# Halving the last pixel tile of the first 1x1 convolution in an eight-core deformable-convolution block

## The chip, the cores and the metric

One Trainium2 chip, all 8 cores. Each core computes half of the rows of one of four images, with its own weights in SBUF and its own scratch table in device memory. The metric is device microseconds of the slowest core.

## The reference

Two bottleneck layers, one behind the other, on `x` of 4 x 1024 x 64 x 64 in float32. What the change touches lies in the first one:

```python
out = relu(frozen_bn(conv2d(x, w1), g1, b1, m1, v1))     # 1x1, 1024 -> 256 channels
offset = conv2d(out, w_off, pad=1, bias=b_off)           # 3x3, 256 -> 18
out = deform_conv3x3(out, offset, w2, pad=1, dil=1)      # nine bilinear samples per pixel, 256 -> 256
out = relu(frozen_bn(out, g2, b2, m2, v2))
x = relu(frozen_bn(conv2d(out, w3), g3, b3, m3, v3) + x) # 1x1, 256 -> 1024
```

The second layer multiplies `x` by a block mask, runs a grouped 1x1, a grouped 3x3 and a grouped 1x1 (four groups, masks between them), adds the residual and takes a relu. The sample positions of `deform_conv3x3` can lie anywhere in the image, so each core computes the first 1x1 for all 64 rows of its image, and only then samples from it.

## The kernel before, in words

Every core has four phases, which overlap where their data allow it.

The first 1x1 goes in eight tiles of eight image rows (512 pixels, `PIX`), `N_A = 8` steps `n`, in the order `ORDER`, so that step 7 is the tile of rows 24 to 31. One step takes the 1024 input channels in eight chunks `k` (`KC`). For each chunk ScalarE writes the rounded high part (`x_high_part`, L727, tile `x_hi`), VectorE the low rest (`x_low_part`, L896, tile `x_lo`), and TensorE multiplies three products for each of the two output halves `m` (L520 to L522): 48 matmuls of 512 columns for a step. `x_hi` and `x_lo` are rings of five chunks (`XR`), so ScalarE runs at most five chunks ahead. The sums of even and odd steps lie in two pairs of PSUM banks (`psA`, `psD`).

When a step is done, ScalarE activates its two sums (`mid_relu`, L737, tiles `mid` or `window`). In ScalarE's order this stands in the next step ahead of its chunk 2. TensorE turns the result from channels by pixels to pixels by channels with eight transposes into the two banks `psV` (`turn_mid`, L471), in the next step behind chunk 3. ScalarE copies the two banks to `pixels` (`pixels_copy`, L746), in the next step ahead of chunk 6. SyncE stores `pixels` to the table in device memory with four DMAs of 256 KB (`store_pixels`, L368): two halves of 64 partitions (the two image rows of a 128-pixel tile), each to two places `dy`, as every table cell holds a pixel and the one below it. `pixels` has two buffers, `n % 2`; each has a semaphore `table_stored`. Behind the last step no next step hides these: the two relus, the eight transposes, the two copies and the four stores of step 7 follow each other.

The offset convolution (`offconv`, L493) of six blocks of rows, its turning (`turn_offs`, L504) and the positions (`positions` on VectorE) need `mid` of neighbouring rows. Block 0 goes after step 2. Blocks 1 to 4 stand in TensorE's order behind `turn_mid(N_A - 1)`.

The sampling begins on GpSimd: it waits until both `table_stored` semaphores hold all stores of all steps, then issues 153 indirect DMAs (L452), each of which gathers the four corners of 128 samples (a table entry of 4 KB for each sample) into one of seven `corners` buffers. For each tap ScalarE weighs the first corner (`weigh`, L787), VectorE adds the others (L1033), TensorE turns and sums (L552, `psV`) and multiplies by `w2` (L572 to L574, `psD`). The rest of layer one and all of layer two is spread between the taps of later blocks, and SyncE stores the output.

What orders the work around the change is the written order of each engine, and semaphores: `x_high`, `x_low`, `chunk_done` (64 chunks), `mid_ready` (two for each step), `turned`, `pixels_ready` (two for each step), `table_stored`. SyncE's queue holds the loads of `x`, the stores and the weights in one hand-written order, with the stores of steps 5 to 7 last.

## Time and profile before

| what | us |
|---|---|
| median of 3 timed runs | 468.5 |
| lowest and highest of them | 465.21, 496.23 |
| the profiled execution, its own time | 462.75 |
| span of its slowest core (core 4) | 460.8 |
| spans of the eight cores | 455.3 to 460.8 |
| granted clock, mean of core 4 | 0.980 |

The span goes from the first to the last instruction of one core. The profiled execution's own time is 1.95 us longer than the span of its slowest core, for what lies around it. All times of rows are microseconds from the start of the span. A granted clock of 1.00 is 2.4 GHz, and 0.50 is 1.2 GHz.

### The profile page before, as it was taken

To read this page: it belongs to the slowest core of one execution; us is meant where nothing else is said; L and a number is where in the kernel's file an instruction comes from. 1 tells how busy PE (TensorE), PEld (TensorE's weight loads), DVE (VectorE), ACT (ScalarE), POOL (GpSimd) and SP (SyncE) were. 2 spreads that over 40 slices of the span, in tenths; PEclk is the share of its full clock that TensorE was granted. 3 is DMA by queue.
4 is the path that set the end of the run, shared out by engine and by line. 5 is a ranking of instruction groups with operands and counts; after the bars stand their busy time and mean duration, and the time that the engine had idled before them with its cause. 6 is when DMAs were issued, how large, how long until landed. Compare 5 with 4: busy or idle time off the path is not lost.

```text
span 460.8 us, 7816 instructions; the slowest of 8 cores (455.3 to 460.8 us)
## 1 busy us (share of the span) xinstructions
PE 417.0 (90%) x2745; PEld 324.9 (71%) x2745; DVE 337.5 (73%) x771; ACT 265.0 (58%) x585; POOL 158.4 (34%) x165
## 2 busy tenths in 40 slices
PE   2799999999848677699989999999999999999994
PEld 1577678787316566599778986798768876796652
DVE  2575474643148978689799999899988888899454
ACT  2464455454316545668566675877676665665443
POOL 1000000000055566457555555464544444330000
PEclk9999999999988979899999999999999999999999
DMA  7999979997579979998999999999998899972205
GB/s 206 313 332 299 303 220 289 278 236 204 128 214 317 300 233 297 296 315 281 304 289 321 279 307 293 329 309 290 274 300 267 215 265 299 319 236 88 77 24 204
DMA packets 48979, 119.26 MB, mean 259 GB/s; under 512 B 5259, under 2 KB 19979, under 8 KB 48940
## 3 DMA queue, kind: packets, MB, share of 16 engines
q0 software_dynamic: 22400, 81.27, 58.0%
q1 hardware_dynamic: 26108, 36.44, 26.1%
q10 hardware_dynamic: 432, 1.05, 0.7%
q8 instruction: 21, 0.34, 0.3%
q14 instruction: 18, 0.15, 0.2%
HBM read 101.44 MB, written 17.31 MB: 258 GB/s over the span
## 4 chain that ended last, share of the span: by engine, by line
PE 69%; DVE 10%; SPq 9%; issue 5%; ACT 4%; DMA 3%; ACTq 0%; DVEq 0%
PE psV L552 11%; PE psD L572 8%; PE psR L636 8%; PE psD L573 7%; PE psD L574 7%; DVE val L1033 4%; PE psA L595 4%; PE psA L596 3%; PE psA L600 3%; SPq L350 3%; PE psR L619 3%; DMA corner_table<-pixels 3%; SPq L368 2%; PE psA L672 2%; PE psD L520 2%
## 5 line engine op out<-in xcount | busy, mean ns | idle before, releaser
L452 POOL DMA_INDIRECT corners<-corner_table,samples x153 | 153.3, 1002 | 188.8 <-DVE val L1033 94.7
L1033 DVE SCALAR_TENSOR_TENSOR val<-corners,samples,val 128x256 f32<-128x256 f32 (+1 forms) x360 | 150.7, 478 | 17.4 <-issue 13.7
L787 ACT ACTIVATE val<-corners,samples 128x256 f32<-128x256 f32 (+1 forms) x252 | 110.9, 499 | 48.1 <-DMA corners<-corner_table,samples 35.5
L572 PE MATMUL psD<-valT_hi,w_hi 128*128 128x384 f32 (+2 forms) x216 | 79.8, 369 | 15.9 <-DVE valT_lo L1040 15.9
L552 PE MATMUL psV<-const_sb,val 128*128 128x128 f32 (+1 forms) x504 | 77.4, 278 | 7.2 <-DVE val L1033 7.1
L800 ACT ACTIVATE valT_hi<-psV 128x384 fp32r<-128x384 f32 (+2 forms) x108 | 49.5, 458 | 56.7 <-PE psV L552 47.6
L552 PEld LDWEIGHTS psV<-const_sb,val 128*128 128x128 f32 (+1 forms) x504 | 62.8, 144 | 15.0 <-issue 10.3
L896 DVE TENSOR_TENSOR x_lo<-y,x_hi 128x512 fp32r<-128x512 f32 x64 | 41.6, 687 | 41.9 <-ACT x_hi L727 41.7
L574 PE MATMUL psD<-valT_lo,w_hi 128*128 128x384 f32 (+2 forms) x216 | 71.2, 330 | 0.0
L573 PE MATMUL psD<-valT_hi,w_lo 128*128 128x384 f32 (+2 forms) x216 | 71.2, 330 | 0.0
L1040 DVE TENSOR_TENSOR valT_lo<-psV,valT_hi 128x384 fp32r<-128x384 f32 (+2 forms) x108 | 54.4, 519 | 16.3 <-ACT valT_hi L800 12.7
L572 PEld LDWEIGHTS psD<-valT_hi,w_hi 128*128 128x128 f32 x216 | 41.4, 192 | 33.8 <-DVE valT_lo L1040 22.8
L727 ACT ACTIVATE x_hi<-y 128x512 fp32r<-128x512 f32 x64 | 35.6, 628 | 13.3 <-DMA y<-in_x 13.3
L573 PEld LDWEIGHTS psD<-valT_hi,w_lo 128*128 128x128 f32 x216 | 41.7, 193 | 0.0
L574 PEld LDWEIGHTS psD<-valT_lo,w_hi 128*128 128x128 f32 x216 | 41.5, 192 | 0.0
L520 PE MATMUL psA<-x_hi,w_hi 128*128 128x512 f32 x64 | 26.7, 417 | 11.6 <-DVE x_lo L896 11.3
L636 PE MATMUL psR<-ga,gw_sb 64*64 64x320 f32 (+1 forms) x432 | 35.7, 463 | 0.4 <-DVE ga L1094 0.4
L595 PE MATMUL psA<-def_hi,w_hi 128*128 128x384 f32 (+2 forms) x96 | 33.2, 350 | 0.0
L596 PE MATMUL psA<-def_hi,w_lo 128*128 128x384 f32 (+2 forms) x96 | 30.5, 323 | 0.0
L825 ACT ACTIVATE y<-y,bn_shift 128x384 f32<-128x384 f32 (+2 forms) x48 | 26.4, 582 | 6.1 <-DVE y L1062 6.1
L1062 DVE SCALAR_TENSOR_TENSOR y<-psA,bn_scale,y 128x384 f32<-128x384 f32 (+2 forms) x48 | 26.8, 576 | 3.8 <-PE psA L600 3.6
L520 PE MATMUL psD<-x_hi,w_hi 128*128 128x512 f32 x64 | 26.3, 411 | 0.7 <-DVE x_lo L896 0.3
(110 smaller groups left out, 510.8 us busy)
## 6 DMA issues: line engine op xcount, KB each, us to landing
y<-in_x SPq DMA_DIRECT2D x15, 1024.0 KB, 15.2
corner_table<-pixels SPq DMA_DIRECT2D x32, 256.0 KB, 6.6
out<-y SPq DMA_DIRECT2D x12, 384.0 KB
out<-y SPq DMA_DIRECT2D x12, 320.0 KB
raw<-in_w POOLq DMA_DIRECT2D x6, 512.0 KB, 8.5
corners<-corner_table,samples POOLq DMA_INDIRECT x153
y<-in_x SPq DMA_DIRECT2D x3, 256.0 KB, 7.5
gw_sb<-in_gw SPq DMA_DIRECT2D x1, 576.0 KB, 10.1
```

Source lines behind the costliest of these rows:

```text
L452: nc.gpsimd.indirect_dma_start(corners[0:parts, n % GS, :], None, cells, bass.IndirectOffsetOnAxis(ap=index.bitcast(U32), axis=0),).then_i ...
L520: pe.matmul(banks[m][:], w1_hi[:, k, chunk], hi, start=k == 0, stop=False)
L552: mm = pe.matmul(psV[m][:, t * P:t * P + parts], val[0:parts, g % 2, sum_of(t, corner), m * P:(m + 1) * P], ident[0:parts, 0:parts], is_tr ...
L572: pe.matmul(psD[o][:, 0:px], w2_hi[:, m, k, chunk], hi, start=k == 0 and m == 0, stop=False)
L573: pe.matmul(psD[o][:, 0:px], w2_lo[:, m, k, chunk], hi, start=False, stop=False)
L574: mm = pe.matmul(psD[o][:, 0:px], w2_hi[:, m, k, chunk], lo, start=False, stop=last)
L595: pe.matmul(ps, w3_hi[:, k, chunk], hi[:, k, 0:px], start=k == 0, stop=False)
L636: mm = pe.matmul(rows_of(psR[half][to:to + 64, 0:rows * IMG]), gw2_sb[part, slot, j, :], ga[part, e % 2, slot, above + ky:above + ky + row ...
L787: nc.scalar.activation(val[0:parts, g % 2, sum_of(t, corner), :], corners[0:parts, n % GS, corner * CMID:(corner + 1) * CMID], ACT.Copy, s ...
L800: nc.scalar.activation(valT_hi[:, m, 0:px], psV[m][:, 0:px], ACT.Copy).then_inc(valT_ready, 1)
L1033: v.scalar_tensor_tensor(total, corners[0:parts, slot, corner * CMID:(corner + 1) * CMID], sample(h, corner, t, k)[0:parts], total, ALU.mu ...
L1040: v.tensor_tensor(valT_lo[:, m, 0:px], psV[m][:, 0:px], valT_hi[:, m, 0:px].bitcast(F32), ALU.subtract).then_inc(valT_rest, 1)
```

## The change

Step 7 (`END`) is run twice, as two halves of 256 pixels (`HALVES`, `span`, `width`): 16 chunks of 256 columns, so 96 matmuls of half the width, 16 high parts on ScalarE and 16 low parts on VectorE. The first half sums in `psD`, the second in `psA` (`conv1_banks`). The relus, the turn, the copy and the stores of the first half stand where those of a former step stand, inside of the second half: relus ahead of its chunk 2, four transposes behind its chunk 3, one copy ahead of its chunk 6. Behind the second half follow two relus of 256 columns, four transposes, one copy and its stores. The stores of step 7 become eight DMAs of two 128-pixel tiles each (128 KB): four for the first half on SyncE, and for the second half two on SyncE and two on ScalarE's queue. `mid_ready` gets two more counts (`ALL_MID`), and offset block 2, which uses a bank of `psA`, waits for all of them.

```diff
+END = N_A - 1
+HALVES = lambda n: range(2) if n == END else range(1)
+CHUNK_NO = lambda n, k, half: KC * (n + half) + k
+HALF_PX = PIX // 2
+span = lambda n, half: slice(half * HALF_PX, (half + 1) * HALF_PX) if n == END else slice(0, PIX)
+width = lambda n: HALF_PX if n == END else PIX
+ALL_MID = 2 * N_A + 2
...
+        conv1_banks = lambda n, half: ps_conv1[(n + half) % 2]
...
+        def stored_rows(row, par, tiles, half, dy):
+
+            first_slot = row + half + 1 - dy
+            rows = table[first_slot:first_slot + 2 * len(tiles)].rearrange("(t two) c e -> two c t e", two=2)[0]
+            return rows[:, :, dy * CMID:(dy + 1) * CMID], pixels[64 * half:64 * half + 64, par, tiles[0]:tiles[-1] + 1]
...
-        STORES = [4 if ORDER[n] else 5 for n in range(N_A)]
+        STORES = [8 if n == END else 4 if ORDER[n] else 5 for n in range(N_A)]
...
-            def store_pixels(n):
-
-                sp.wait_ge(pixels_ready, 2 * n + 2)
+            def store_pixels(n, tiles=range(TILES), halves=range(2)):
+
+                sp.wait_ge(pixels_ready, 2 * n + tiles[-1] // 2 + 1)
...
-            for n in range(5, N_A):
-                store_pixels(n)
+            store_pixels(5)
+            store_pixels(6)
+            store_pixels(END, range(0, 2))
+            store_pixels(END, range(2, TILES), [0])
...
-                pe.wait_ge(mid_ready, 2 * (max(STEP_OF[t] for t in tiles) + 1))
+                newest = max(STEP_OF[t] for t in tiles)
+                pe.wait_ge(mid_ready, ALL_MID if newest == END or b == 2 else 2 * (newest + 1))
...
+                for half in HALVES(n):
+                    banks, px = conv1_banks(n, half), width(n)
+                    if n >= 2:
+                        pe.wait_ge(mid_ready, 2 * (n + half - 1))
+                    for k in range(KC):
+                        c = CHUNK_NO(n, k, half)
...
+                            hi, lo = x_hi[:, c % XR, 0:px], x_lo[:, c % XR, 0:px]
+                            pe.matmul(banks[m][:, 0:px], w1_hi[:, k, chunk], hi, start=k == 0, stop=False)
+                            pe.matmul(banks[m][:, 0:px], w1_lo[:, k, chunk], hi, start=False, stop=False)
+                            mm = pe.matmul(banks[m][:, 0:px], w1_hi[:, k, chunk], lo, start=False, stop=k == KC - 1)
+                        mm.then_inc(chunk_done, 1)
+                        if n >= 1 and k == 3 and half == 0:
+                            turn_mid(n - 1)
+                        if k == 3 and half == 1:
+                            turn_mid(END, 0)
...
-            turn_mid(N_A - 1)
+            turn_mid(END, 1)
...
+                        if n and k == 2:
+                            for m in range(MC):
+                                if half == 0:
+                                    mid_relu(n - 1, m)
+                                else:
+                                    mid_relu(END, m)
+                        if n and k == 6:
+                            if half == 0:
+                                pixels_copy(n - 1, 0)
+                                pixels_copy(n - 1, 1)
+                            else:
+                                pixels_copy(END, 0)
...
+                        x_high_part(n, k, half)
+            for m in range(MC):
+                mid_relu(END, m, 1)
+            pixels_copy(END, 1)
+
+            act.wait_ge(pixels_ready, 2 * N_A)
+            for dy in range(2):
+                to, px = stored_rows(ROWS * ORDER[END] + 4, END % 2, range(2, TILES), 1, dy)
+                act.dma_start(to, px).then_inc(table_stored[END % 2], 16)
             for b in range(1, 4):
                 offs_copy(b)
...
-                for k in range(KC):
+                for half, k in ((half, k) for half in HALVES(n) for k in range(KC)):
...
-                    x_low_part(n, k)
+                    x_low_part(n, k, half)
```

## Rows read from the trace of the kernel before

**Rows 1.** The list of cores: span and mean granted clock of core 4.

```profile
core 4: 460.8 us, clock 0.980
```

**Rows 2.** The page, parts 1 and 4: TensorE's share, and the chain.

```profile
PE 417.0 (90%) x2745; PEld 324.9 (71%) x2745; DVE 337.5 (73%) x771; ACT 265.0 (58%) x585; POOL 158.4 (34%) x165
...
PE 69%; DVE 10%; SPq 9%; issue 5%; ACT 4%; DMA 3%; ACTq 0%; DVEq 0%
```

**Rows 3.** Timeline, 100 to 142 us: start, length, engine, line, count, idle before.

```profile
103.12 0.39 PE L520 MATMUL psD<-x_hi,w_hi 128*128 128x512 f32 x1
103.32 1.45 ACT L737 ACTIVATE window<-psA,bn_shift,bn_scale 128x512 f32<-128x512 f32 x2 [2.73 <-PE psA L522]
...
115.45 1.45 ACT L737 ACTIVATE window<-psD,bn_shift,bn_scale 128x512 f32<-128x512 f32 x2 [3.77 <-PE psD L522]
116.95 1.09 PE L471 MATMUL psV<-const_sb,window 128*128 128x128 f32 x8 [1.54 <-ACT window L737]
117.65 1.08 ACT L746 ACTIVATE pixels<-psV 128x512 f32<-128x512 f32 x2 [0.75 <-PE psV L471]
...
118.85 3.46 SPq L368 DMA_DIRECT2D corner_table<-pixels  x4
...
126.52 1.03 POOL L452 DMA_INDIRECT corners<-corner_table,samples  x1 [55.60 <-DVE scratch L948]
...
131.56 0.55 PE L504 MATMUL psR<-const_sb,offs 128*128 128x128 f32 x3
...
135.70 1.30 ACT L787 ACTIVATE val<-corners,samples 128x256 f32<-128x256 f32 x3 [5.77 <-DMA corners<-corner_table,samples]
...
138.53 2.64 PE L552 MATMUL psV<-const_sb,val 128*128 128x128 f32 x10 [6.42 <-DVE val L1033]
```

**Rows 4.** SyncE's first two stores of step 7, and its last: timelines.

```profile
118.85 1.24 SPq L368 DMA_DIRECT2D corner_table<-pixels  x2
...
121.00 1.31 SPq L368 DMA_DIRECT2D corner_table<-pixels  x1
```

**Rows 5.** DMA, 119.4 to 125.4 us: GB/s in 40 slices, and the issues.

```profile
GB/s 0 0 0 0 61 225 177 177 198 212 171 171 212 191 191 191 212 184 171 191 184 143 164 212 300 300 307 280 253 239 253 191 198 198 191 191 205 164 82 0
...
corner_table<-pixels SPq DMA_DIRECT2D x4, 256.0 KB, 4.2
```

**Rows 6.** Tile corner_table, 117.5 to 127 us: from issue to landing.

```profile
DMA to landing us min/median/max: 3.1/4.2/4.6
```

**Rows 7.** Chain of waits, 100 to 110 us: start, length, what.

```profile
104.77 0.53 ACT x_hi L727
...
105.32 0.70 DVE x_lo L896
...
106.07 0.50 PE psD L520
...
109.09 0.87 PE psV L471 x8
```

**Rows 8.** Timeline of TensorE, 403 to 405 us: six matmuls of 256 columns.

```profile
403.75 0.28 PE L572 MATMUL psD<-valT_hi,w_hi 128*128 128x256 f32 x1
...
404.47 0.49 PE L552 MATMUL psV<-const_sb,val 128*128 128x128 f32 x3
```

**Rows 9.** Groups by line and shape: count, busy us, mean ns of one.

```profile
L746 ACT ACTIVATE pixels<-psV 128x512 f32<-128x512 f32 x16 | 8.7, 595 | 20.9 <-PE psV L471 20.9
...
L811 ACT ACTIVATE deformed<-psD,bn_shift,bn_scale 128x256 f32<-128x256 f32 x2 | 1.0, 562 | 2.6 <-PE psD L574 2.6
...
L1048 DVE TENSOR_TENSOR def_lo<-deformed,def_hi 128x256 fp32r<-128x256 f32 x2 | 0.8, 420 | 1.6 <-ACT def_hi L820 1.6
L820 ACT ACTIVATE def_hi<-deformed 128x256 fp32r<-128x256 f32 x2 | 0.7, 412 | 0.0
```

**Rows 10.** Windows: busy of PE, PEld, DVE, ACT, POOL, then clock, DMA share, GB/s.

```profile
132.10:138.50 6.40, 0.01 (x1) 0.01 (x1) 2.10 (x6) 1.88 (x5) 2.32 (x3) 0.71 0.99 293
138.50:141.20 2.70, 2.67 (x14) 1.96 (x18) 1.58 (x5) 0.91 (x3) 1.93 (x2) 0.50 0.94 291
```

More of the change, by code:

```diff
@@ L356, in load_x_again @@
                 sp.dma_start(x_of(n)[:, 4 * i:4 * i + 4], x[n, :, 4 * i:4 * i + 4]).then_inc(x_in[n % 4][i], 16)
-            def store_pixels(n):
-                sp.wait_ge(pixels_ready, 2 * n + 2)
+            def store_pixels(n, tiles=range(TILES), halves=range(2)):
+                sp.wait_ge(pixels_ready, 2 * n + tiles[-1] // 2 + 1)
                 sp.sem_inc(sp_waits, 1)
-                i0, par = ROWS * ORDER[n], n % 2
-                for half in range(2):
-                    px = pixels[64 * half:64 * half + 64, par]
+                i0, par = ROWS * ORDER[n] + 2 * tiles[0], n % 2
+                for half in halves:
                     for dy in range(2):
-                        first_slot = i0 + half + 1 - dy
-                        rows = table[first_slot:first_slot + ROWS].rearrange("(t two) c e -> two c t e", two=2)[0]
-                        sp.dma_start(rows[:, :, dy * CMID:(dy + 1) * CMID], px).then_inc(table_stored[par], 16)
+                        to, px = stored_rows(i0, par, tiles, half, dy)
+                        sp.dma_start(to, px).then_inc(table_stored[par], 16)
                 if ORDER[n] == 0:
@@ L466, in turn_mid @@
                     pe.wait_ge(pixels_ready, 2 * n)
-                for half in range(2):
+                for half in range(2) if part is None else [part]:
                     for tt in range(2):
@@ L720, in _, with x_high_part @@
         def _(act):
-            def x_high_part(n, k):
-                c = KC * n + k
+            def x_high_part(n, k, half):
+                c, px = CHUNK_NO(n, k, half), width(n)
                 act.wait_ge(*x_piece(n, PIECE_OF[k] if n == 0 else k // 4))
@@ L726, in x_high_part, with mid_relu @@
                     act.wait_ge(chunk_done, c - XR + 1)
-                nc.scalar.activation(x_hi[:, c % XR, :], x_of(n)[:, k, :], ACT.Copy).then_inc(x_high, 1)
-            def mid_relu(n, m):
-                act.wait_ge(chunk_done, KC * (n + 1))
+                nc.scalar.activation(x_hi[:, c % XR, 0:px], x_of(n)[:, k, span(n, half)], ACT.Copy).then_inc(x_high, 1)
+            def mid_relu(n, m, half=0):
+                px = width(n)
+                act.wait_ge(chunk_done, KC * (n + half + 1))
                 if n == 0:
@@ L736, in mid_relu @@
                     act.wait_ge(window_edge, 1)
-                nc.scalar.activation(mid_of(n, m), ps_conv1[n % 2][m][:], ACT.Relu,
+                nc.scalar.activation(mid_of(n, m)[:, span(n, half)], conv1_banks(n, half)[m][:, 0:px], ACT.Relu,
                                      bias=bn_shift[:, m:m + 1], scale=bn_scale[:, m:m + 1]).then_inc(mid_ready, 1)
@@ L891, in split_low, with x_low_part @@
                 v.tensor_tensor(lo, raw_piece(i), hi.bitcast(F32), ALU.subtract).then_inc(weights_split, 1)
[L893 to L894 removed]
+            def x_low_part(n, k, half):
+                c, px = CHUNK_NO(n, k, half), width(n)
                 dve.wait_ge(x_high, c + 1)
[L896 to L897 removed]
+                v.tensor_tensor(x_lo[:, c % XR, 0:px], x_of(n)[:, k, span(n, half)], x_hi[:, c % XR, 0:px].bitcast(F32),
+                                ALU.subtract).then_inc(x_low, 1)
             def window_edges(n):
@@ L996, in _ @@
             for n in range(N_A):
-                for k in range(KC):
+                for half, k in ((half, k) for half in HALVES(n) for k in range(KC)):
                     if n == 0 and k in ROUND_AT:
```

59 lines of the change are left out of this document (17 added, 42 removed).

## The prediction

> **What bounds the kernel now.** I read the list of cores first, then the page's busy shares and chain, then the timeline between 100 and 142 us, which holds the last tile of the first 1x1, and last the DMA views of that stretch. The list gives core 4 as the slowest, at full clock for nearly all of the span [rows 1]. The page shows TensorE busy for 90% of the span and 69% of the chain [rows 2], so over most of the span only what shortens or moves TensorE's work counts. The change touches the one place where TensorE waits longest: after its last offset turn at 131.56 it starts the first tap at 138.53, with 6.42 us of idle ahead [rows 3]. What it waits for goes back in one line: the first tap needs VectorE's sums, these ScalarE's first weighing at 135.70, which sat 5.77 us for a gather, and the first gather starts at 126.52 [rows 3]. For that gather the profile names a VectorE instruction, but by the code the positions of block 0 were done in step 3. What is left in GpSimd's list of waits is the stores of the table: the last of them is issued at 121.00 [rows 4], lands 4.2 us later by the median [rows 5], and the slices of the DMA view fall to nothing at about 125.2 [rows 5]. So the chain of this stretch is: end of the 1x1 (relus from 115.45), turn from 116.95, copies from 117.65 to 118.73, first store issued at 118.85 [rows 3], last landing about 125.2, first gather 1.3 us behind it. Whatever that landing gains, the sampling phase should gain.
>
> **The change part by part.** All sums are on the profiled execution (462.75 us; 1.95 of it lie around the span of core 4).
>
> *Columns on TensorE.* Before, step 7 lasts from its first matmul at 103.12 to the relu at 115.45 [rows 3], 12.33 us. Of that, 0.87 are the eight transposes of step 6 [rows 7] and about 0.5 a stall behind the relus, where the matmul at 106.07 takes 0.50 [rows 7]. This leaves 10.96 us for 48 matmuls, 0.228 each. Six matmuls of 256 columns take from 403.75 to 404.47 [rows 8], 0.12 each, so a half is not half as long. 96 of them are 11.52 us: +0.56.
>
> *The four interruptions.* Two half chunks are 12 matmuls, 1.44 us, and that is all that TensorE has in hand while ScalarE does something else. I take a high part of 256 columns as 0.41 and a low part as 0.42, from the same operations on 256 columns [rows 9].
> (a) Relus of step 6 inside of the first half: they end at 104.77 [rows 3, 7], then high and low part, 105.60; TensorE is out of work at 103.12 + 1.44 = 104.56. Stall 1.04.
> (b) Turn and copies of step 6: from the turn's start the first copy begins after 0.70 (116.95 to 117.65) and both take 1.08 [rows 3], then 0.83 for the parts: 2.61, against 0.87 + 1.44 = 2.31 of work. Stall 0.30.
> (c) Relus of the first half, inside of the second: they start about 0.2 behind the first half (as 103.12 to 103.32 [rows 3]), two of 256 columns take 1.0 [rows 9], then 0.83: 2.03 against 1.44. Stall 0.6.
> (d) Turn and copy of the first half: 0.70 + 0.60 for one copy [rows 9] + 0.83 = 2.13, against 0.44 (four of the eight transposes) + 1.44. Stall 0.25.
> Together 2.2 where 0.5 stood: +1.7. The four transposes of (d) are new in this place: +0.44. So the 1x1 ends 0.56 + 1.7 + 0.44 = 2.7 us later. Not shown before is any half-width step, so I bound this: if the stalls stay at 0.5 it is +1.0, if they are half as long again as I make them, +3.8.
>
> *The tail.* Two relus of 256 columns take 1.0 in place of 1.45 [rows 3, 9]; the first copy starts 0.70 behind the turn as before, and one copy replaces two: 0.60 for 1.08. That is -0.93. The last `pixels` are ready at 118.73 + 2.7 - 0.93 = 120.5 (before: 118.73).
>
> *The stores.* Before, 1 MB goes out behind that point. From the first issue (118.85) to the last landing (125.2) it takes 6.35 us: data move from about 120.0, 1.15 behind the issue, until 125.2, 1.05 MB at some 200 GB/s [rows 5]. Four issues on SyncE take 3.46 us [rows 3], the first two 1.24 [rows 4], so the last issue ended 2.9 us ahead of the end of the data: the data, not the issuing, set the landing. Afterwards half of the bytes remain. Two issues on SyncE beside two on ScalarE end about 1.24 behind the first. With the same 1.15 and 0.52 MB at 200 GB/s (2.6), and 0.1 for the semaphores, the last landing is 3.85 behind the first issue: -2.5. Bounds: no store landed in under 3.1 [rows 6], so at best -3.25; if the second pair, 0.6 behind the first, takes the longest landing of 4.6 [rows 6], it is 5.2, so -1.15. I take 3.85, as the rate of the slices is the nearest row. The first half's four stores start near 116 and their 0.5 MB are gone by 120, ahead of the others; those of step 6 go out earlier by about what (a) and (b) leave.
>
> *Sum.* +2.7 - 0.93 - 2.5 = -0.75 (rounded). First gather at 125.8 in place of 126.52. Bounds of the sum: 1.0 - 0.93 - 3.25 = -3.2 and 3.8 - 0.93 - 1.15 = +1.7.
>
> *What moves and costs nothing.* The offset blocks behind the last turn start 1.75 + 0.4 us later at most, so the last offset turn of 131.56 becomes about 133.5. TensorE's next work starts at 138.53 - 0.75, so it stays in the shadow of the gathers with about 4 us to spare. ScalarE issues two DMAs (about 1.2 us by SyncE's [rows 4]) ahead of its copies of the offsets; block 1 of these comes 3.3 us behind the turn, so they are ready before it. The new wait of offset block 2 for all relus is met before the last turn even begins. SyncE has nothing behind its last stores but the outputs, 150 us later.
>
> By the Trainium skill, page "DMA: Bandwidth & Descriptors", section "Anatomy of one DMA — SWDGE (gpsimd) path", a DMA costs about 2.0 us that do not shrink with its bytes, and the bytes at 436 GB/s. That was measured on GpSimd's path; here it would make 4.4 us of the old 1 MB and 3.2 of the new half, so -1.2 in place of my -2.5, and the sum +0.55. For the old stores the trace disagrees, 6.35 us at about 200 GB/s, so I keep the rate; what bears the rule out is that a store of 256 KB took at least 3.1.
>
> **The rivals.**
> *A landing that does not shrink.* If a store of 128 KB takes as long to land as one of 256 KB (4.2 to 4.6 [rows 5, 6]), the second pair lands 0.6 + 4.2 to 4.6 = 4.8 to 5.2 behind the first issue, and 1.55 to 1.15 are saved, not 2.5. Against 2.7 - 0.93 = 1.77 lost ahead of it the kernel gets 0.2 to 0.6 slower: about 463.2 on the profiled execution. It decides from a landing of 4.6 behind the first issue. For it: the least landing of 3.1 for a quarter of the data is half of the 6.35 for all of it. Against it: the slices show an even rate of 200 GB/s and more from start to end.
> *The clock stays up.* TensorE idles 6.4 us, and the granted clock is 0.71 on average in that stretch and 0.50 in the 2.7 us behind it, that is 1.2 GHz [rows 10]. The ten transposes there take 2.64 [rows 3], where eight take 0.87 at 2.4 GHz [rows 7], so ten 1.09. With the last turn later by 2 and the first tap earlier by 0.75 the idle time shrinks to some 3.7 us. If the clock then does not fall, 1.5 us more are saved: -2.3, 460.5. Against it: the clock had already fallen within the idle time, and VectorE and the gathers may set the pace there anyway, as DMA share is 0.94 to 0.99 [rows 10].
> *Nothing arrives.* The first gather moves, but the gathers behind it are held by the DMA engines and the seven buffers, and the end stays: 462.75.
>
> **How the numbers follow.** Forecast (-0.75): 0.45. Landing that does not shrink (slower): 0.30. Clock stays up: 0.13. Nothing arrives: 0.07. Anything else: 0.05. The timed runs lie above the profiled execution: 465.21 and 468.5, and one of 496.23 that I leave aside. The middle of 462.75, 465.21 and 468.5 is 465.2, and 465.2 - 0.75 = 464.5 is the predicted time. The range takes the sum's bounds around the runs: 462.75 - 3.2 is 459.6, and 468.5 + 1.7 is 470.2; I cut both a little, 460 to 470. Within 2% of 465 means 456 to 474, about what a measurement of this kernel can tell from no change; the idle time that could be won at all is 6.4 us, less than that. So faster by over 2%: 0.02, slower by over 2%: 0.03, the rest within.
>
> **What would show it right or wrong.** In the profile after: step 7 lasts 15 us in place of 12.33, with TensorE idle for some 2.2 us in four places; matmuls of 256 columns 0.12 apart; one copy between the last turn and the last stores, ready near 120.5; the last landing 3.85 behind the first of the last stores; first gather at 125.8; span 460.1. A landing of 4.6 or more and a first gather past 126.6 would show the slower rival. A clock of 1.00 around the first tap would show the third. If the first gather moves by more than 0.5 us and the first weighing does not, the gathers and not the stores set the start, and the forecast's reason is wrong.

## The result, and the profile after

The changed kernel is slower by 0.7%: ratio of its time to that of the kernel before 1.0072, 95% interval 1.0047 to 1.0097; medians 469.31 and 468.5 us over 23 executions each. By the ratio that is some 3.3 us lost, where 0.75 us of gain were forecast. The profiled execution took 465.38 us. Executions in a slower state of the chip, in most of which the cores of one die show a lower granted clock, count in the medians and are left out of every ratio and mean span.

The list of cores of the changed kernel: the slowest is now core 5, and the cores of die 1 stand above those of die 0.

```profile
core 0: 456.3 us, clock 0.978
core 1: 459.6 us, clock 0.976
...
core 4: 461.0 us, clock 0.984
core 5: 463.6 us, clock 0.984
```

Step 7 of the changed kernel, timelines of TensorE and ScalarE on core 4 (as [rows 3] for before: start, length, engine, line, count, idle before):

```profile
102.27 0.28 PE L538 MATMUL psD<-x_hi,w_hi 128*128 128x256 f32 x1
102.47 1.45 ACT L758 ACTIVATE window<-psA,bn_shift,bn_scale 128x512 f32<-128x512 f32 x2 [3.16 <-PE psA L540]
...
104.74 0.38 PE L538 MATMUL psD<-x_hi,w_hi 128*128 128x256 f32 x1 [0.87 <-DVE x_lo L928]
104.96 0.28 PE L539 MATMUL psD<-x_hi,w_lo 128*128 128x256 f32 x1
105.08 0.28 PE L540 MATMUL psD<-x_lo,w_hi 128*128 128x256 f32 x1
...
112.37 0.39 PE L538 MATMUL psA<-x_hi,w_hi 128*128 128x256 f32 x1 [0.44 <-DVE x_lo L928]
...
117.68 1.02 ACT L758 ACTIVATE window<-psA,bn_shift,bn_scale 128x256 f32<-128x256 f32 x2 [1.94 <-PE psA L540]
118.75 0.66 PE L487 MATMUL psV<-const_sb,window 128*128 128x128 f32 x4 [1.11 <-ACT window L758]
119.44 0.60 ACT L767 ACTIVATE pixels<-psV 128x512 f32<-128x512 f32 x1 [0.75 <-PE psV L487]
120.07 1.56 ACTq L807 DMA_DIRECT2D corner_table<-pixels  x2
```

From the first matmul to the last relus it is 117.68 - 102.27 = 15.41 us, against 12.33: +3.08. From there to the last copy's end it is 2.36, against 3.28: -0.92.

How long the last stores take depends on the core. The first gather starts 7.0 us behind the last copy on core 4 and 5.1 on core 5; over the cores it is 6.5 to 7.0 on the even ones and 4.7 to 5.1 on the odd ones (before: 7.8 on all). The DMA view of core 4, 119.8 to 126.8 us, shows why (GB/s in 40 slices of 0.175 us, then queues):

```profile
GB/s 0 0 0 0 0 0 0 0 23 176 181 152 170 299 351 346 375 205 322 299 59 0 0 0 94 0 0 0 0 6 6 12 12 6 0 0 0 0 0 0
...
q10 hardware_dynamic: 288, 0.26, 11.3%
q8 instruction: 1, 0.02, 0.9%
```

The stores' data are through by 123.5, but for a handful of packets at 124.9 to 125.7. Ahead of these stands one transfer of another queue, 16 KB of TensorE's instructions (the slice of 94; 124.07 to 125.02 by its record). The gather waits for that handful.

What follows on core 5, the slowest, timeline of 118 to 138 us:

```profile
123.97 1.00 POOL L468 DMA_INDIRECT corners<-corner_table,samples  x1 [55.13 <-DMA corner_table<-pixels]
...
128.49 0.55 PE L521 MATMUL psR<-const_sb,offs 128*128 128x128 f32 x3
...
131.39 1.16 PE L510 MATMUL psA<-window,woff_sb 128*32 128x315 f32 x3 [0.77 <-issue]
131.44 0.94 POOL L468 DMA_INDIRECT corners<-corner_table,samples  x1 [0.27 <-issue]
...
133.58 2.51 PE L510 MATMUL psA<-window,woff_sb 128*32 128x315 f32 x21 [1.03 <-issue]
...
134.56 0.49 ACT L775 ACTIVATE offs<-psR 128x384 f32<-128x384 f32 x1 [8.73 <-remote]
134.57 0.38 DVE L969 TENSOR_REDUCE batch_scratch<-psR 128x54 f32<-128x216 f32 x1 [5.13 <-remote]
134.95 2.10 ACT L819 ACTIVATE val<-corners,samples 128x256 f32<-128x256 f32 x5
```

The first gather starts at 123.97. The turn of the third offset block (`turn_offs(2)`) ends at 129.04. But the two instructions that wait for its count (the increment of the semaphore `offs_turned`), ScalarE's copy of the fourth block and VectorE's read of the third, start at 134.56 and 134.57, both put down to "remote". TensorE itself only creeps meanwhile: of the fourth block's next matmuls 12 run from 128.97, three at 131.39, and the rest from 133.58, with "issue" as the reason for the gaps, so no semaphore that the profile shows holds it. The first weighing stands behind that copy in ScalarE's order and starts at 134.95, 11.0 us behind the first gather. The semaphore records give the same: the turn's count goes up at 134.5, 5.4 us behind its last matmul. Two causes can be left out. No load of TensorE's instructions falls in this stretch (on core 5 one ends at 123.22, the next starts at 139.56), and the granted clock is 1.00 from 123.9 to 141. The chain of core 5 (100 to 150 us: start, length, what) has this gap and a second one, where the fifth block's turn, over at 142.19, is counted at 147.08; the chain of the same core before has one, 5.26 us from 135.41:

```profile
129.43 5.04 another core or an unknown queue
...
143.03 4.05 another core or an unknown queue
```

On core 0 nothing is late: the copy follows the turn at once, and the first weighing comes 7.35 us behind the first gather (124.19).

```profile
127.33 0.55 PE L521 MATMUL psR<-const_sb,offs 128*128 128x128 f32 x3
...
127.98 0.49 ACT L775 ACTIVATE offs<-psR 128x384 f32<-128x384 f32 x1 [3.31 <-PE psR L521]
131.54 2.19 ACT L819 ACTIVATE val<-corners,samples 128x256 f32<-128x256 f32 x5 [3.07 <-DMA corners<-corner_table,samples]
```

It is one die of the chip: cores 4 to 7 here and in four of the runs below, which shared one chip, cores 0 to 3 in the other eleven, on three other chips; it is called the late die from here on. The trace of before has it as well, only further on. On its core 5 the fourth block's turn is counted 8.2 us late (140.67), and what waits for it stands behind the first weighing (132.77):

```profile
131.90 0.55 PE L504 MATMUL psR<-const_sb,offs 128*128 128x128 f32 x3
135.60 2.45 PE L552 MATMUL psV<-const_sb,val 128*128 128x128 f32 x10 [3.16 <-issue]
...
140.75 0.44 ACT L754 ACTIVATE offs<-psA 128x320 f32<-128x320 f32 x1 [5.34 <-remote]
```

Here TensorE has run the first tap's transposes, from 135.60, before that count comes. So what is late is the count, whether TensorE has gone on to other matmuls or not.

### The profile page after: what moved, and what is told of

It is laid out like the page before. It is cut to its first block, busy times and chain, and to the rows that moved or that the text cites. A ratio compares the mean times of both kernels' runs of the same rounds, so it can differ in the third digit from the quotient of the medians.

```text
span 463.6 us, 7945 instructions; the slowest of 8 cores (456.3 to 463.6 us)
## 1 busy us (share of the span) xinstructions
PE 421.9 (91%) x2793; PEld 329.3 (71%) x2793; DVE 337.7 (73%) x779; ACT 266.7 (58%) x595; POOL 156.9 (34%) x165
## 4 chain that ended last, share of the span: by engine, by line
PE 63%; DVE 13%; DMA 9%; ACT 5%; issue 4%; another core or an unknown queue 2%; SPq 1%; POOL 0%; ACTq 0%; DVEq 0%; POOLq 0%
PE psV L572 9%; PE psD L592 7%; PE psR L656 6%; DVE val L1065 6%; DMA corners<-corner_table,samples 6%; PE psD L594 6%; PE psD L593 6%; PE psA L615 4%; PE psA L616 3%; PE psA L620 3%; DMA y<-in_x 3%; PE psR L639 2%; PE psD L538 2%; PE psA L538 2%
## 5 line engine op out<-in xcount | busy, mean ns | idle before, releaser
L928 DVE TENSOR_TENSOR x_lo<-y,x_hi 128x512 fp32r<-128x512 f32 (+1 forms) x72 | 42.3, 628 | 45.0 <-ACT x_hi L747 44.8
L747 ACT ACTIVATE x_hi<-y 128x512 fp32r<-128x512 f32 (+1 forms) x72 | 36.6, 581 | 11.2 <-DMA y<-in_x 11.2
L538 PE MATMUL psA<-x_hi,w_hi 128*128 128x512 f32 (+1 forms) x80 | 32.2, 403 | 8.6 <-DVE x_lo L928 8.1
L540 PE MATMUL psA<-x_lo,w_hi 128*128 128x512 f32 (+1 forms) x80 | 30.7, 383 | 0.0
L539 PE MATMUL psA<-x_hi,w_lo 128*128 128x512 f32 (+1 forms) x80 | 30.7, 383 | 0.0
```

Of the source, the lines that this page charges most:

```text
L538: pe.matmul(banks[m][:, 0:px], w1_hi[:, k, chunk], hi, start=k == 0, stop=False)
```

## The experiments

In the expectations of the first four runs theory A is that the later 1x1 and the landing set the first gather, and the span follows it; theory B that late counts of the offset turns on one die set the slowest core. Times "behind step 6" count from the first activation of step 6. "Other die" is the one that is not late. Mean spans are set against those of the kernel before in the same job, as chips differ; their differences have standard errors of 0.3 to 0.7 us on the other die, and of 0.5 to 1.4 on two cores of the late die.

**The parts of the change.** *The stores alone:* before, with the eight stores of 128 KB on two queues behind the whole tile.

```diff
-            for n in range(5, N_A):
-                store_pixels(n)
+            store_pixels(5)
+            store_pixels(6)
+            store_pixels(END, range(0, 2))
+            store_pixels(END, range(2, TILES), [0])
...
+            for dy in range(2):
+                act.dma_start(to, px).then_inc(table_stored[END % 2], 16)
```

> The kernel before with the halved stores alone: the multiply of step 7 stays whole, its eight stores of 128 KB go out by halves, the last four on two queues. Theory A (the 1x1 ends 3.1 us later, and that is what is lost): nothing is lost here and the landing gains, the first gather about 2 us earlier than before, ratio to before 0.995 to 0.997. Theory B (the offset turns of TensorE now fall into the gathers, their increments come late on cores 4 to 7, and ScalarE's and VectorE's first sample work waits for them): the gathers start 2 us earlier while the offset turns stay, so block 2's turn falls into the gathers here too, and the gain is eaten: 0.999 to 1.003, with the first weighing on cores 5 and 7 no earlier than before.

Ratio 0.9975 (0.9925 to 1.0025), which does not tell the two theories apart. First gather 22.3 us behind step 6, 0.9 sooner; other die 0.9 shorter. On cores 1 and 3, odd ones of the late die, the third turn's count is 4.2 us late, and still they are 1.2 shorter: on core 1 ScalarE's copy starts at 132.57 and the first weighing at 132.96, 7.8 behind the first gather, where the other die has 6.7 to 8.1. A late count costs only what outlasts the wait for the first gather's data.

*The halves with the old stores:* the changed kernel with `store_pixels(END)` and four stores of 256 KB.

> The changed kernel with the stores of before: step 7 in two halves, but four stores of 256 KB on SyncE behind both copies. Theory A: pixels ready 2.2 us later than before and nothing saved, the first gather 2.2 later, ratio 1.005; the changed kernel, with its saved store time, should not be slower than this. Theory B: TensorE and gathers are both 2 to 3 us late, so the overlap is nearly as before and the ratio is 1.005 too, but the changed kernel at 1.007 is then slower than this one though its first gather is on average 2 us earlier. Equal or larger than the changed kernel (1.007 or more) speaks against B.

Ratio 1.0041 (0.9991 to 1.009). First gather 25.7, 2.5 later than before; other die 2.9 longer. So the halved stores are worth 2.4 us of the first gather on average (25.7 against 23.3), 3.3 on the odd cores and 1.5 on the even ones, where 2.5 was forecast for all. The odd cores of the late die are 3.5 longer, 1.0 more than their gather: blocks and gathers are both late here, and the third turn ends 2.0 behind the first gather (2.3 before).

*The last stores on one queue:* the changed kernel with `store_pixels(END, range(2, TILES))` on SyncE, and none on ScalarE.

> The changed kernel with the last half's four stores on SyncE alone. Theory (the last stores are bound by issue on one queue, about 0.65 us each): first gather 0.7 to 1.3 us later than in the changed kernel's odd cores, 5.8 to 6.5 us behind the last copy, no split of even and odd cores from the instruction load or a smaller one. On the affected die the first gather then comes nearer to the turn of the third block (3.5 to 4.5 us ahead of its end instead of 5.4), the increments are still late. Ratio 1.004 to 1.010, as in the changed kernel. Rival (the second queue brings or costs over 1 us): span of the other die +1 or -1.

Ratio 1.0102 (1.0047 to 1.0156). First gather 6.5 to 6.9 behind the last copy on all cores; other die 2.0 longer than before. So with the second queue the first gather comes some 1.7 us sooner on the odd cores (24.3 against 22.6 behind step 6), and no sooner on the even ones. How much of it is the queue's own is not shown: on one queue the instruction load gets ahead of the last packets on the odd cores too (core 1: load 121.40 to 123.14, last packets until 124.18).

*The tail by halves, the multiply whole:* before, with the activations, turn, copies and stores of step 7 by halves.

```diff
-            for half in range(2):
-                mid_relu(N_A - 1, half)
+            for half in range(2):
+                for m in range(MC):
+                    mid_relu_part(m, half)
```

> The kernel before with the last tile's multiply whole, as it was, and its activations, turn, copies and stores by halves, on two queues for the last. No columns and no stalls of halves: 1x1 ends as before (12.1 us behind the first activation of step 6), copies done at 14.8 to 15.4, first gather 20.5 to 21.8. Theory (on the affected die TensorE is held from 2.3 us behind the first gather, so that a sooner gather gives nothing there): other die 455 to 456 against 457.2 before, odd cores of the affected die no faster than in the kernel before (460 to 465), ratio 0.997 to 1.006. Rival (only the later 1x1 made the change slower): both dies 1 to 2 us faster, ratio 0.995 to 0.998.

Ratio 1.0006 (0.9961 to 1.005). First gather 22.1, 1.1 sooner; other die 1.3 shorter, odd cores of the late die unchanged (0.1, standard error 0.9). No later 1x1, a sooner gather, and no gain on those two cores: that speaks against the rival of this run, though the interval still holds its 0.998. On its core 3, on the late die, the first gather starts at 124.0 and ScalarE's timeline shows the same wait:

```profile
134.31 0.49 ACT L769 ACTIVATE offs<-psR 128x384 f32<-128x384 f32 x1 [9.87 <-remote]
134.69 2.09 ACT L808 ACTIVATE val<-corners,samples 128x256 f32<-128x256 f32 x5
```

**The later 1x1.** The changed kernel with the activations of the step before two chunks later in the halves.

```diff
-                        if n and k == 2:
+                        if n and k == (4 if n == END else 2):
```

> The changed kernel with the relus of step 6 and of the first half ahead of chunk 4 of the halves in place of chunk 2, so that TensorE has four half chunks in hand (2.9 us) while ScalarE activates. Both theories: the two stalls behind the relus (about 1.0 and 0.6 us) go, the 1x1 ends about 1.6 us earlier than in the changed kernel, its first gather too; ratio to before 1.003 to 1.004. If it stays at 1.007, the length of the 1x1 does not set the time.

Only two executions could be compared, so it has no ratio. The 1x1 ended 13.4 us behind step 6 in place of 15.2, the first gather came 1.8 sooner than in the changed kernel, and the other die was 1.6 shorter than before; the odd cores of the late die were 3.4 longer.

**The changed kernel again,** as measure for the next three.

> The changed kernel as it is, as the measure for the next runs on the same chip. Both theories: even cores' first gather 6.5 to 7.1 us behind the last copy of the turned tile, odd cores' 4.8 to 5.1; ratio 1.005 to 1.010; on the die whose offset blocks are not disturbed the mean span is 0 to 1.5 us over that of the kernel before.

Ratio 1.0084 (1.0034 to 1.0135). Other die +0.3, even cores of the late die +0.4, odd ones +5.0: all of the loss is in these two cores.

**The instruction load.** The changed kernel with 160 waits that are met when they come, so that TensorE's loads fall elsewhere.

```diff
+                        for _ in range(4 if 1 <= n <= 5 else 0):
+                            pe.wait_ge(x_low, c)
                         pe.wait_ge(x_low, c + 1)
```

> The changed kernel with 160 waits more in TensorE's program (four ahead of each chunk of steps 1 to 5, each for a chunk that is long there, in time in which TensorE waits for the next chunk). With the 96 instructions that the halves add this makes 256, so that TensorE's 16 KB instruction loads behind the 1x1 stand at the instructions where they stood before. Theory: the late landing on the even cores is such a load among the last stores' packets. Then the load that began at 121.3 on core 0 moves to 127 or later and another falls at 110 to 113; the first gather comes 4.8 to 5.3 us behind the last copy on all cores, 1.7 us sooner on the even ones; the mean span of the even cores of the undisturbed die falls by 1.7 us against the changed kernel, that of the odd ones by 0 +- 0.5. Rival (the even cores' landing is late for another reason, such as two cores that share something): the first gather stays 6.5 to 7.1 us behind on the even cores and no span moves. The ratio may stay where it is in either case, if the slowest core is an odd one of the disturbed die.

The load came at 119.2 to 121.2, about the end of the last copy and ahead of the last stores' data, which is not where it was expected. The landing did as the theory said: first gather 4.6 to 5.4 us behind the last copy on all cores. The DMA view of core 4, 120.1 to 127.1 us, has no packets behind 123.8, and no instruction queue:

```profile
GB/s 0 0 0 0 0 0 0 0 82 205 158 170 187 369 363 357 246 187 316 281 76 0 0 0 0 0 0 0 0 0 0 0 0 0 0 0 0 0 0 0
...
q10 hardware_dynamic: 288, 0.26, 11.1%
```

The span is less clear: the even cores of the other die gained 0.7 us, where 1.7 was expected (standard error 0.9). Those of the late die, whose gathers now also start some 2 us sooner, became 3.3 us slower than in the changed kernel: their third turn now ends 5.5 and 4.9 us behind the first gather (cores 0 and 2), in place of 3.5 and 2.9, and its count is 4.7 and 5.1 late. Ratio 1.0114 (1.0062 to 1.0165).

*The same shift with the later activations:*

> The same shift of TensorE's instruction loads, and the two activations of the step before stand ahead of the fifth chunk of the halves instead of the third, as in the run with later activations. Theory (the 1x1's lateness and the landing set the first gather, and the span follows the first gather one to one where the offset blocks are not disturbed): 1x1 ends 13.4 us behind the first activation of step 6, copies done at 15.8, first gather at 20.8 on all cores, which is 2.4 us sooner than before; mean span of the undisturbed die 453.6 to 455 against 457.3 before; ratio 0.993 to 1.000. Rival (the gathers' own chain has slack elsewhere): first gather sooner, span as in the kernel before within 0.5 us.

First gather 20.7, other die 1.5 shorter than before, odd cores of the late die 3.1 longer; ratio 1.0044 (0.9988 to 1.0101). 

*Before, with 96 such waits,* as many as the halves add instructions:

> The kernel before with 96 such waits in TensorE's program, so that its instruction loads stand where the halves put them. Theory of the loads: the load that began at 127.2 on core 0 now begins at 121 to 122 and shares the DMA engines with the whole stores (about 119.9 to 124.5); the packets of one DMA engine come up to 0.96 us later; first gather 23.2 to 24.2 us behind the first activation of step 6, span of the undisturbed die +0 to +1.0. Rival (loads cost nothing): 23.2, no change. It tells whether part of the 3.3 us lies in the 96 instructions alone.

First gather 24.5, 1.3 later than before, other die 1.5 longer; ratio 1.0029 (0.9981 to 1.0078). DMA view of core 0, 121.2 to 125.2 us: the last packets stand again behind the load.

```profile
GB/s 185 256 297 328 266 328 307 266 246 256 236 246 205 195 205 195 184 205 195 164 328 164 164 62 0 0 0 0 0 0 10 10 10 10 10 10 20 0 0 0
...
q8 instruction: 1, 0.02, 1.5%
```

So the place of TensorE's loads alone moves this kernel's first gather by over 1 us, in both directions.

**What makes the turn late.** *The first gather waits for the third block's turn:*

```diff
+            pool.wait_ge(offs_turned, 3)
```

> The changed kernel; the first gather waits for the turn of the third offset block (TensorE's increment) as well. It tells whether the gathers make that increment late. Theory (TensorE's increments and matmuls are held up on one die from about 2.3 us behind the first gather): the turn's increment comes with its matmul's end on all cores (delay under 0.1 us, 3.4 to 5.8 in the changed kernel on that die), first gather 28.0 to 28.3 us behind the first activation of step 6 on all cores, first weighing 35 to 36. Rival (TensorE is late on that die whatever the gathers do): increments late by 3 to 6 us as before, first gather 31 to 34 on that die. Span: +4 to +5 us on the other die against the changed kernel; on the odd cores of the affected die only +1 to +3.

The turn's count came with its matmul on all eight cores, within 0.02 us, and the copy behind it at once. Core 5, on the late die of this chip:

```profile
131.13 0.55 PE L523 MATMUL psR<-const_sb,offs 128*128 128x128 f32 x3
...
131.78 0.49 ACT L777 ACTIVATE offs<-psR 128x384 f32<-128x384 f32 x1 [3.31 <-PE psR L523]
132.64 1.02 POOL L470 DMA_INDIRECT corners<-corner_table,samples  x1 [61.07 <-DVE batch_scratch L971]
```

The next turn ended 2.3 us behind the first gather and was 0.4 to 0.6 late on the late die, as the third turn is in the kernel before, where it also ends 2.3 behind. So the lateness follows the gathers. Both dies were 5.3 to 5.8 us longer, as the first gather came 5.5 later; ratio 1.0171 (1.005 to 1.0291). The odd cores of the late die lost only 3.5, less than their gather: the loss on top is gone with the late count (three executions).

*A quarter of each row gathered:* 1 KB in place of 4 KB. It leaves out three of the four corners and weighs the first in their place, so that it computes something else, with as many instructions.

```diff
-                        corners[0:parts, n % GS, :], None, cells,
+                        corners[0:parts, n % GS, 0:CMID], None, cells,
...
```

> The changed kernel; every gather takes only the first quarter of each row (1 KB instead of 4 KB), and all four corners are weighed from that quarter, so that the number of gathers, of their rows and of all other instructions stays. The span is shorter for that reason and is not compared. Theory A (TensorE is held by the bytes that the gathers move): the third offset block's turn has its increment within 0.6 us of its matmul's end on all cores. Theory B (GpSimd's issuing of the gathers holds it): increments 3 to 6 us late on the odd cores of one die, as in the changed kernel.

The turn's count was still 5.1 us late on the odd cores of the late die, and 3.4 to 3.5 on its even ones, with a DMA share of 0.28 over the nine microseconds from the first gather in place of 0.73, and a granted clock of 1.00. Timelines of GpSimd and of TensorE, core 1:

```profile
127.28 1.01 POOL L468 DMA_INDIRECT corners<-corner_table,samples  x1 [54.66 <-DMA corner_table<-pixels]
...
134.67 0.94 POOL L468 DMA_INDIRECT corners<-corner_table,samples  x1 [0.27 <-issue]
```

```profile
132.17 0.55 PE L521 MATMUL psR<-const_sb,offs 128*128 128x128 f32 x3
132.65 1.08 PE L510 MATMUL psA<-window,woff_sb 128*32 128x320 f32 x9
134.75 0.47 PE L510 MATMUL psA<-window,woff_sb 128*32 128x320 f32 x2 [1.02 <-issue]
136.95 2.58 PE L510 MATMUL psA<-window,woff_sb 128*32 128x320 f32 x25 [1.72 <-issue]
```

Not the bytes, then. What stayed the same is GpSimd's issuing: seven gathers from 127.28 to 135.61, as many as there are buffers, then a pause. TensorE's count comes 2.3 us behind the last of them (137.87), in the changed kernel's core 5 2.1 behind (132.38 to 134.5). That holds for these cores and not for all: with the stores alone the counts of cores 1 and 3 come as the seventh gather starts, and on core 4 of the changed kernel the third turn's count comes at 131.47, ahead of the seventh gather (134.65). So what ends the lateness is not shown.

**Getting out of the way.** *The waiting instructions moved:* the changed kernel with the fourth block's copy behind the first weighing, VectorE's read of the third behind the first sums, and the fourth turn behind the first turned samples.

> The changed kernel, with the copy of offset block 3 on ScalarE behind the first weighing, the positions of block 2 on VectorE behind the first sums, and the turn of block 3 on TensorE behind the first turned samples. Nothing ahead of the first weighing then waits for the turn of offset block 2. Theory A: no change against the changed kernel, ratio to before 1.007. Theory B: the 3 us that cores 5 and 7 lose between the first gather and the first weighing come back, ratio 1.000 to 1.003, and the first weighing follows the first gather by 7.5 to 8 us on all eight cores.

The first weighing came 6.4 to 8.4 us behind the first gather on all cores, near theory B's 7.5 to 8. But on cores 1 and 3 TensorE's own turned samples then came 8 to 12 us behind the weighing, where 2.8 is usual. Ratio 1.0015 (0.9977 to 1.0053), within theory B's 1.000 to 1.003; odd cores of the late die +1.9, where the changed kernel, run again on another chip, has +5.0. So taking the waits out of the way gives back a part, some 3 us, and no gain over before is left.

*The third turn ahead of the fourth block's matmuls,* and what follows moved behind the first turned samples:

```diff
             turn_offs(1)
+            turn_offs(2)
             offconv(3)
-            turn_offs(2)
-            offconv(4)
-            turn_offs(3)
...
```

> The changed kernel with the third offset block's turn ahead of the fourth block's matmuls; the fourth block's copy behind the first weighing; the fourth block's turn and the fifth block's matmuls behind the first turned samples. Theory: the turn then ends 25.2 us behind the first activation of step 6, 2.9 behind the first gather of the odd cores, and its increment is at most 1.5 us late, so that nothing ahead of the first weighing waits: first weighing 7.2 to 8.3 us behind the first gather on the odd cores of the affected die as well (10.9 to 11.3 in the changed kernel), their span 3 us less; ratio 0.998 to 1.003 to the kernel before. The other die as in the changed kernel, -0.5 to +1 (the deferred block costs group 0 some time). Rival (the loss of 3.3 us is the 1x1's lateness and the landing, not the offset blocks): the slowest cores stay, ratio 1.005 to 1.010. What can spoil it: TensorE itself is held up in the fourth block's matmuls, and the first turned samples come late (as with the offsets moved behind, 8 to 12 us).

The step came as expected, the result did not. No third turn was late, and the first weighing came 6.5 to 8.1 us behind the first gather. But the ratio is 1.0141 (1.009 to 1.0191). The order itself costs something: the other die is 1.3 longer with its first gather where it was before. On the late die all four cores are longer, by 5.3 on average; on core 5 a late count, of the fourth block's matmuls, now holds ScalarE behind its first weighings, ahead of the next group's:

```profile
132.39 1.30 ACT L818 ACTIVATE val<-corners,samples 128x256 f32<-128x256 f32 x3 [4.49 <-DMA corners<-corner_table,samples]
...
140.81 0.49 ACT L774 ACTIVATE offs<-psR 128x384 f32<-128x384 f32 x1 [3.75 <-remote]
```

The same order with the later activations:

> The same order of the offset blocks, and the activations of the step before ahead of the fifth chunk of the halves. Theory: 1x1 ends 1.8 us sooner than in the changed kernel, first gather 20.5 to 22 us behind the first activation of step 6; other die 455 to 456 against 457.2 before; odd cores of the affected die 458 to 461; ratio 0.990 to 0.998. Rival (only the order of the offset blocks or only the 1x1 counts): as the run with that part alone.

Ratio 1.0057 (1.0 to 1.0113); the other die +0.6 although its gathers start 1.7 sooner. And with the stores alone:

> The kernel before with the whole multiply, the halved stores on two queues, and the same order of the offset blocks. First gather 22.3 as with the stores alone; the turn ends 1.5 us sooner against it than there, no increment of it late; other die 456.4 (as with the stores alone), odd cores of the affected die 457 to 459 against 460 to 461 before; ratio 0.990 to 0.997. Rival (the order of the offset blocks costs as much in group 0 as it saves): 0.997 to 1.003.

One execution could be compared; it decides nothing. In its profile no third turn is late.

**The runs with the order of the offset blocks as it was, side by side** (us, against before in the same job; gather and turn from the profile, spans as means; "left" is the span's change less the gather's):

```
                      odd cores of the late die                other die
                      gather turn behind count  span  left     gather span  left
                             gather      late
stores alone          -0.85  3.1 to 3.2  4.2    -1.2  -0.3     -1.0   -0.9   0.1
tail by halves        -1.05  3.2 to 3.6  4.3, 6.6 +0.1  1.1    -1.2   -1.3  -0.1
one queue             +1.0   3.3 to 3.7  6.3, 6.6 +4.9  3.9    +1.1   +2.0   0.9
changed, again        -0.4   4.7 to 5.2  5.6, 5.8 +5.0  5.4    +0.2   +0.3   0.1
shifted               -0.5   4.7 to 5.3  5.2, 5.6 +5.1  5.6    -0.6   +0.1   0.7
later activations     -2.3   4.7 to 5.2  5.3, 5.6 +3.4  5.7    -1.8   -1.6   0.2
later, shifted        -2.75  5.5         5.1    +3.1  5.9      -2.5   -1.5   1.0
before, 96 waits      +1.2   1.1         0.0    +1.1 -0.1      +1.3   +1.5   0.2
halves, old stores    +2.5   2.0         0.1, 3.1 +3.5  1.0    +2.5   +2.9   0.4
gathers wait          +5.5   1.0 ahead   0.0    +3.5 -2.0      +5.5   +5.8   0.3
```

On the other die the span follows the first gather, within 1.0 us. On the odd cores of the late die a loss of 5.4 to 5.9 comes on top wherever the third turn ends 4.7 us or more behind the first gather; between 3.1 and 3.7 it is -0.3, 1.1 and 3.9; at 2.0 or less there is none clear of the error of the means. Before, it ends 2.3 behind. Of the two changes that bring the gather forward without the halves of the multiply, the tail by halves pays on these cores what it gains on the other die, and the stores alone do not. No version beat both kernels: the nearest, the stores alone, cannot be told from before.

## Why the prediction was wrong

*The columns:* 0.119 us a matmul, 96 of them +0.5 (forecast 0.56). Right. *The interruptions:* idle of 1.03, 0.24, 0.60 and 0.19 us in the four places, where 1.04, 0.30, 0.6 and 0.25 were worked out. Right, each. What was missed is small: the first matmul behind each of six restarts takes 0.20 to 0.23 to the next, not 0.12 (104.74 to 104.96 above), +0.57 in all. With it the 1x1 ends 3.08 later in place of 2.7. *The tail:* -0.92 for -0.93.

*The stores:* right on the odd cores. There the gather starts 4.7 to 5.1 us behind the last copy where 5.3 was forecast, and against step 6 that is 0.5 to 0.9 us sooner than before, where 0.7 was forecast. On the even cores the gather comes up to 1.7 us later than the term has it, as a load of 16 KB of TensorE's instructions gets ahead of the last packets; the instructions that the halves add moved it there, as the run of before with 96 waits bears out. The prediction counted what those instructions cost TensorE and not that they are themselves fetched. By the Trainium skill, page "Runtime: NRT & Kernel Launch", section "Instruction fetch mechanics", a sequencer fetches blocks of 16 KB, 256 instructions, over a DMA queue of its own, and crossing such a boundary is mostly hidden. The trace agrees on the size and shows no wait of TensorE at the load; what pays here is a store in flight, 1.3 us of the first gather in the kernel before with 96 waits. By the rule of the Trainium skill that the prediction weighed (page "DMA: Bandwidth & Descriptors", section "Anatomy of one DMA — SWDGE (gpsimd) path"), an estimate of 2.3 us comes out for a store of 128 KB; on core 5 they landed after 2.4 to 3.4, median 2.5. For small stores the trace agrees, and the prediction's bound, that no store lands in under 3.1, did not hold. That the whole of the stores gained 2.4 on average, beside the forecast 2.5, is in part luck: it is the mean of 3.3 on the odd cores, where stores landed faster than the rate of the slices gave, and 1.5 on the even ones, where the load held them.

*The step that failed* is the one under "What moves and costs nothing": that the offset blocks, some 2 us later, stay "in the shadow of the gathers with about 4 us to spare". On the other die they do (core 0: last turn over at 131.15, first turned samples at 134.37). On the odd cores of the late die TensorE's counts are late from 2 to 3 us behind the first gather on, and whatever of the offset blocks is left by then comes some 5 us later. Before, the third block's turn just escaped: 2.3 us behind the first gather, 0.5 to 0.7 late, and nothing ahead of the first weighing needed the fourth. The change moved both ends the wrong way, the blocks 2.2 us later and the gathers of the odd cores 0.7 sooner. ScalarE's copy and VectorE's read, in order ahead of the first weighing and sums, passed the delay on. The prediction named nothing queued behind the offset copies on ScalarE, and its rows of this stretch are of core 4, where no wait is put down to "remote": there the third count was 0.5 us late and the fourth 4.6, and neither held up a weighing. On core 5 of the same trace the "remote" wait of 5.34 us stood in plain sight. The prediction's own last sign came true on core 5: against step 6 the first gather moved 0.5 us forward and the first weighing 3.3 back. But it was not the gathers that held it.

*The rivals.* A landing that does not shrink: its two signs came on core 4, a landing of 5.4 us and a first gather at 127.07, but from the instruction load; with the old stores the gather is 2.4 later. The slower side came, by another mechanism. The clock: on core 5 the granted clock is 1.00 from 123.9 to 141, with 1.19 us of idle time ahead of the first tap, where [rows 10] had 0.50 behind 6.42 us of it, and the ten transposes take 1.5 us in place of 2.64; on core 4 it is still 0.55 (138.5 to 141.2). That gain is there on core 5 and is much smaller than the loss. Nothing arrives: on the other die the span follows the first gather, so no.

Shown: that the loss sits in two cores of one die, that the late counts follow the gathers and the loss on top goes with them, that it is neither the gathers' bytes nor a load of TensorE's instructions nor the clock, and that moving the waits behind takes back only a part. Argued only: that it is GpSimd's issuing and not another thing that comes with each gathered row, such as its descriptors; no run has fewer gathers or rows. That its even cores lost 0.4 us only goes with their gathers, which started some 1.8 us later: with the load shifted they start as early as the odd ones', and these cores lose 3.7 against before. Open: why it is one die, and what ends the lateness.

## What to carry to other kernels

When an edit moves work later and a gather sooner, look at what then runs beside it on another engine, and read that stretch on every core, not on the slowest of the kernel before alone: a wait for "remote" that costs nothing today names what will cost next. Count the instructions that an edit adds as transfers too, and where the next instruction load falls: padding by waits that are already met tells in one run whether a landing is late for that. A gain at a handover is judged against the slowest core: here six of eight cores held while two lost 5 us.

## What was not expected of the hardware

- On one die, not the same on every chip, TensorE stops, "issue", and its counts come late while GpSimd issues gathers: up to 6.6 us behind the third turn, 8.2 behind the fourth in the kernel before and 9.0 in that kernel with 96 waits, where TensorE had gone on to other matmuls. On the other die they come within 0.02 us in the same stretch.
- It starts 2 to 3 us behind the first gather (a turn that ends 2.3 behind is 0.4 to 0.7 us late, with the third turn ahead one at 2.6 not yet). It does not come from the bytes: with a quarter of them the odd cores' count is 5.1 us late.
- A 16 KB load of TensorE's instructions, 0.9 to 1.0 us long, held the last few packets of a 128 KB store back by over 1 us.
- A TensorE matmul of 256 columns behind a gap takes 0.20 to 0.23 us to the next one, where 0.12 is usual.
